# Two-layer cross-attention and feed-forward kernel: order of the first transfers, 28 filler matmuls, first normalisation on VectorE, new turns

## The chip, the cores and the metric

One Trainium2 chip, all 8 cores; each core computes 4 of the 32 sequences, and no core talks to another. The time is that of the slowest core, in microseconds of the device. The profile is of one execution, on the slowest core (core 7), and has the span from the first to the last instruction; the other cores' spans and TensorE clocks are beside it.

## What is computed

The reference, cut to what matters:

```python
x = x + attention(layernorm(x), ctx, L0 weights)      # 16 heads of 16, 77 context rows
x = x + ffn0(layernorm(x))                            # ternary weights, 8-bit activations, conv of 3, silu
x = x + attention(layernorm(x), ctx, L1 weights)
x = x + moe(layernorm(x))                             # 16 experts + 1 shared, top 4 of 16 in 2 of 4 groups
```

`x` is 32 x 256 x 256, `ctx` 32 x 77 x 256, all float32.

## The kernel before

A core's 1,024 rows are two **streams**, 0 and 1, of 512 rows (2 sequences, 4 tiles of 128 rows). Each stream has its own buffers and four PSUM banks A to D. Each of the five engines runs both streams' programs as generators: a program yields between pieces of work, and `merge` resumes program 0 or 1 as the next digit of that engine's string in `TURNS` says. So the order of the work on each engine is fixed in advance; an engine that comes to a piece whose input isn't there waits, and all that is behind it, of both streams, waits too. Names below are stream:step, as 1:q(0) for the query projection of stream 1, layer 0.

Steps of layer 0: `ln` (statistics of x on VectorE with `bn_stats`, x as it lands in two halves; 1/sqrt on GpSimd with a `pow`; before the change also the shift on GpSimd, and the scaling into `xn` on ScalarE, L829), `keys` (context times Wk into bank C, L530; ScalarE copies to `kT`, L816), `kblk` (GpSimd spreads `kT` over heads for two sequences, 4 operations, L1299), `vals` (context times Wv, L541; VectorE adds the bias into `v_keys`, L1081; SyncE stores them to DRAM and loads them back in another layout as `v_rows`, L411 and L416/L417; GpSimd masks them into `vals`, L1311), `xT` (8 transposes of `xn` into A and B, L509; ScalarE copies out), `q` (L573, two banks; ScalarE copies out), then per tile of 128 rows three chunks of scores `sc` (L592; VectorE takes the maximum, L1092, and subtracts it, L1098), the exponent on ScalarE (L783), transposes `pt` (L605) and `av` (L619), and at the end `oT` and `wo`.

The feed-forward weights (4 pieces of 512 KB) are turned ternary while attention runs: VectorE sums each piece's magnitudes (`ternary` 0 to 3, L978), TensorE adds over partitions, and GpSimd and VectorE round. `vals`, `keys` of layer 1 and both streams' feed-forward follow, then layer 1's attention and 17 experts of three-pass matmuls (L732, L746).

First transfers before: on SyncE's queue stream 0's x (2 halves of 256 KB), Wq (256 KB), headmask, stream 1's context and x, rowmask, output bias, Wo. On ScalarE's queue stream 0's context, Wk, ident, the column biases, Wv and the value bias; and, after stream 0's scaling, the feed-forward weights (L770).

A matmul call on float32 operands shows as two MATMUL rows. Transposes show as one.

## Time and profile before

| | us |
|---|---|
| three runs | 369.37, 372.36, 388.42 |
| median of them | 372.36 |
| the profiled execution | 369.66 |
| its span, core 7 (and core 0) | 366.8 |
| spans of the eight cores | 364.8 to 366.8 |

Of the profiled execution's 369.66 us, 2.86 lie outside the span. The page has the busy time of each engine, then the span in 40 slices of 9.17 us with a digit for each tenth; `PEclk` is TensorE's granted clock in the same digits. Rows of the timeline have the start, the length and the instruction, and in brackets how long the engine sat idle before and what released it. A matmul row's own length includes the drain behind it, so that the pace of a group is read from the starts.

### The profile page before, as it was taken

The page shows a single profiled execution, that of the slowest core. Times are in us where ns is not written, and L with a number is a line of the kernel's source. Part 1 is how long each engine was busy: PE and PEld are TensorE (multiplying, and loading weights), DVE is VectorE, ACT ScalarE, POOL GpSimd, SP SyncE. Part 2 cuts the span into 40 slices and gives each one's busy share as a digit, 9 for nine tenths or more (in the row PEclk, how much of TensorE's full clock was granted, in tenths as well). Part 3 has the DMA queues.
Part 4 walks back from the last instruction along what each step waited for, and adds up shares of the span by engine and source line. Part 5 has one row for each costly group of instructions (what it writes and reads, how often), then busy time and mean ns, then how long its engine had stood idle before and what let it go on. Part 6 is the DMA issues. An engine that isn't in the chain of part 4 may idle for free.

```text
span 366.8 us, 5296 instructions; the slowest of 8 cores (364.8 to 366.8 us)
## 1 busy us (share of the span) xinstructions
PE 333.1 (91%) x1924; PEld 268.4 (73%) x1924; DVE 226.1 (62%) x485; ACT 182.8 (50%) x312; POOL 179.5 (49%) x138
## 2 busy tenths in 40 slices
PE   1899999998778658999999989999999999999995
PEld 1555889886446443576889857889888898888885
DVE  3356987676798999686867574554363424425323
ACT  1464445265968624375574654544454434525440
POOL 0379079312445439049100111776786686676591
PEclk9999999999989995999999999999999999999999
DMA  7957000000275000000013003472475452894003
GB/s 193 319 59 164 5 3 0 2 0 2 21 161 146 0 2 0 2 20 25 2 43 130 2 0 97 116 211 86 110 222 159 132 160 65 249 238 76 2 0 114
DMA packets 33444, 30.58 MB, mean 83 GB/s; under 512 B 22354, under 2 KB 25452, under 8 KB 33420
## 3 DMA queue, kind: packets, MB, share of 16 engines
q1 hardware_dynamic: 31620, 27.32, 28.5%
q10 hardware_dynamic: 1800, 2.94, 2.8%
q8 instruction: 15, 0.25, 0.3%
q14 instruction: 9, 0.07, 0.1%
HBM read 28.51 MB, written 1.74 MB: 82 GB/s over the span
## 4 chain that ended last, share of the span: by engine, by line
PE 72%; DVE 15%; ACT 7%; DMA 2%; issue 1%; POOL 1%; ACTq 1%; DVEq 0%; POOLq 0%
PE bank_B L732 12%; PE bank_A L732 12%; PE bank_D L619 7%; PE bank_D L746 7%; PE bank_C L746 7%; PE bank_A L592 4%; PE bank_B L592 4%; PE bank_C L605 4%; PE bank_D L573 2%; PE bank_B L645 2%; DMA att_w<-in_att_w 2%; ACT xn L829 2%; PE bank_C L573 2%; PE bank_D L541 2%; DVE arena L962 2%; DVE am_block L970 2%
## 5 line engine op out<-in xcount | busy, mean ns | idle before, releaser
L1337 POOL TENSOR_TENSOR arena<-arena 128x512 f32<-128x512 f32 x32 | 47.9, 1502 | 26.1 <-ACT arena L910 16.9
L1225 DVE TENSOR_TENSOR w_lo<-raw_w,w_hi 128x768 fp32r<-128x768 f32 x34 | 40.9, 1209 | 31.9 <-ACT w_hi L890 31.8
L1343 POOL TENSOR_TENSOR u_lo<-arena,u_hi 128x512 fp32r<-128x512 f32 x34 | 45.7, 1348 | 26.2 <-ACT u_hi L919 26.2
L1249 DVE TENSOR_TENSOR arena<-arena,bank_B 128x512 f32<-128x512 f32 x34 | 23.1, 686 | 49.5 <-POOL arena L1337 39.4
L1271 POOL TENSOR_TENSOR rstd<-var_eps,neg_half 128x4 f32<-128x4 f32 x8 | 8.1, 1014 | 92.4 <-DVE var_eps L956 92.4
L919 ACT ACTIVATE u_hi<-arena 128x512 fp32r<-128x512 f32 x34 | 21.3, 632 | 60.9 <-DVE arena L1249 58.7
L766 ACT ACTIVATE arena<-bank_C 128x512 f32<-128x512 f32 (+2 forms) x50 | 25.8, 528 | 48.4 <-PE bank_C L605 43.7
L619 PEld LDWEIGHTS bank_D<-vals,arena 128*128 128x128 f32 (+1 forms) x320 | 38.8, 192 | 2.2 <-issue 1.9
L619 PE MATMUL bank_D<-vals,arena 128*128 128x51 f32 (+3 forms) x320 | 39.1, 269 | 0.0
L1328 POOL TENSOR_TENSOR arena<-arena 128x510 f32<-128x510 f32 x16 | 20.7, 1298 | 20.8 <-DVE arena L962 20.8
L890 ACT ACTIVATE w_hi<-raw_w 128x768 fp32r<-128x768 f32 x34 | 28.1, 838 | 2.3 <-PE bank_D L746 2.2
L732 PE MATMUL bank_A<-xmT_hi,w_hi 128*128 128x512 f32 x68 | 27.2, 400 | 0.3 <-ACT arena L910 0.3
L732 PE MATMUL bank_A<-xmT_hi,w_lo 128*128 128x512 f32 x68 | 26.7, 392 | 0.0
L732 PE MATMUL bank_B<-xmT_hi,w_hi 128*128 128x512 f32 x68 | 26.6, 391 | 0.0
L732 PE MATMUL bank_B<-xmT_hi,w_lo 128*128 128x512 f32 x68 | 26.5, 390 | 0.0
L732 PE MATMUL bank_A<-xmT_lo,w_hi 128*128 128x512 f32 x68 | 26.5, 390 | 0.0
L732 PE MATMUL bank_B<-xmT_lo,w_hi 128*128 128x512 f32 x68 | 26.5, 389 | 0.0
L910 ACT ACTIVATE arena<-bank_A 128x512 f32<-128x512 f32 x34 | 19.7, 590 | 12.0 <-PE bank_A L732 12.0
L605 PEld LDWEIGHTS bank_C<-ident,arena 128*128 128x128 f32 (+1 forms) x160 | 19.2, 142 | 8.3 <-ACT arena L766 2.1
L605 PE MATMUL bank_C<-ident,arena 128*128 128x128 f32 (+1 forms) x160 | 25.0, 276 | 0.1
L783 ACT ACTIVATE arena<-arena 128x924 f32<-128x924 f32 (+1 forms) x32 | 21.4, 713 | 1.8 <-DVE arena L1098 1.7
L592 PE MATMUL bank_A<-arena 128*128 128x308 f32 (+2 forms) x64 | 20.8, 435 | 1.6 <-ACT arena L766 1.6
(172 smaller groups left out, 831.7 us busy)
## 6 DMA issues: line engine op xcount, KB each, us to landing
raw_w<-in_moe_w SPq DMA_DIRECT2D x34, 384.0 KB, 4.3
arena<-comb_rows SPq DMA_DIRECT2D x16, 512.0 KB, 6.4
raw_w<-in_ff_w ACTq DMA_DIRECT2D x4, 512.0 KB, 6.9
att_w<-in_att_w SPq DMA_DIRECT2D x6, 256.0 KB, 5.4
xin<-in_x SPq DMA_DIRECT2D x4, 256.0 KB, 7.0
out<-xr SPq DMA_DIRECT2D x4, 256.0 KB, 2.3
v_rows_scratch<-v_keys SPq DMA_DIRECT2D x4, 154.0 KB
v_rows<-v_rows_scratch SPq DMA_DIRECT2D x8, 72.0 KB, 3.0
```

Source lines behind the costliest of these rows:

```text
L592: mm = nc.tensor.matmul(bank[b][:, (lo - h0) * CTX:(hi - h0) * CTX], st.qT[:, o, t * P:(t + 1) * P], st.kblk[:, seq, o, lo - 8 * o:hi - 8 ...
L605: mm = nc.tensor.transpose(bank["C"][0:n, j * P:(j + 1) * P], st.prob[:, t % 2, r:r + n], ident[:])
L619: mm = nc.tensor.matmul(bank["D"][:, lo * VW:(hi + 1) * VW], st.probT[0:n, i, :], st.vals[0:n, t // (T // NB), c, 0:hi - lo + 1, :].rearra ...
L732: mm = nc.tensor.matmul(bank[b][:], w[:, k, :], x[:, k, :], start=j == 0, stop=j == 3 * KD - 1)
L746: mm = nc.tensor.matmul(st.yb[t // 2][:, t % 2 * D:(t % 2 + 1) * D], u[:, n % 2, t * P:(t + 1) * P], st.w2(w, n), start=n == 0 and j == 0 ...
L766: return nc.scalar.activation(out, src, func, **kw).then_inc(st.bank_free[b], 1)
L783: nc.scalar.activation(part, part, ACT.Exp, scale=HD ** -0.5).then_inc(st.p_ready, 1)
L890: nc.scalar.activation(st.w_hi[:, n % SPLIT_SLOTS, :], st.raw[:, n % RAW_SLOTS, :], ACT.Copy).then_inc(st.hi_ready, 1)
L1225: nc.vector.tensor_tensor(st.w_lo[:, n % SPLIT_SLOTS, :], st.raw[:, n % RAW_SLOTS, :], st.w_hi[:, n % SPLIT_SLOTS, :].bitcast(F32), ALU.su ...
L1249: nc.vector.tensor_tensor(st.m_t[:, n % 2, :], st.m_silu[:, n % 2, :], bank["B"][:], ALU.mult).then_inc(bank_free["B"], 1)
L1337: nc.gpsimd.tensor_tensor(st.m_silu[:, n % 2, :], st.m_silu[:, n % 2, :], st.comb_b[:, c % 2, j, :], ALU.mult).then_inc(st.u_ready, 1)
L1343: nc.gpsimd.tensor_tensor(st.u_lo[:, n % 2, :], st.m_t[:, n % 2, :], st.u_hi[:, n % 2, :].bitcast(F32), ALU.subtract).then_inc(st.ulo_read ...
```

## The change

1. **Transfers.** SyncE issues stream 0's x and headmask, waits until the first half of that x has landed, issues Wv, Wq and the value bias (Wv and the value bias were on ScalarE's queue), waits until Wk has landed, and only then issues stream 1's context and x. Rowmask goes to ScalarE's queue. Output bias, Wo and the feed-forward weights with the conv constants go out on SyncE's queue behind stream 1's `v_rows` loads of layer 0.
2. **Filler.** TensorE starts with 28 float32 matmuls of 128 columns, `ones` times `ones`, into a bank of stream 1, as soon as `ones` is set.
3. **First normalisation.** VectorE scales all 4 tiles of each stream from `xin`, with mean and 1/sqrt as per-row scalars; ScalarE has no `ln` of layer 0 any more, and neg_mean and the shift are not computed for it.
4. **`kblk`** may be interrupted between its two sequences.
5. **`q`** goes to banks C, D instead of D, C, and the first chunk of scores waits for bank C's read-out alone, the second for D's.
6. **Steps and turns.** `keys` stands before `ln`, and `xT` before `vals`; all five strings are new.

What the strings make of the beginning, by engine. Before:

```
TensorE: 0:keys 0:vals 0:xT 1:keys 0:q 0:q' 1:vals 0:sc(0,0) 0:sc(0,1) 1:xT 0:sc(0,2) 0:sc(1,0) 1:q 1:q'
         1:sc(0,0) 1:sc(0,1) 0:pt(0,0) 0:sc(1,1) 0:pt(0,1) 1:sc(0,2) 1:sc(1,0) 0:av(0,0) ...
VectorE: 0:bn 0:aggr 0:var 1:bn 1:aggr 0:vals 1:var 1:vals 0:max(0,0) 0:sub(0,0) 0:max(0,1) 0:sub(0,1) 0:max(0,2)
         0:sub(0,2) 0:max(1,0) 0:sub(1,0) 0:ternary0 1:max(0,0) 1:sub(0,0) ...
ScalarE: 0:ln 0:keys 0:xT 0:q 1:ln 1:keys 1:xT 0:exp 1:q 0:exp' 1:q' ...
GpSimd:  0:ln 1:ln 0:kblk 1:kblk 0:vals 0:bias 1:vals ...
```

After:

```
TensorE: filler 0:keys 0:xT 0:vals 0:q 0:q' 1:keys 1:xT 1:vals 1:q 0:sc(0,0) 0:sc(0,1) 0:sc(0,2) 1:q' 1:sc(0,0)
         0:sc(1,0) 0:pt(0,0) 1:sc(0,1) 0:sc(1,1) 0:pt(0,1) 1:sc(0,2) 0:av(0,0) ...
VectorE: 0:bn 0:aggr 0:var 0:norm 0:vals 1:bn 1:aggr 1:var 1:norm 1:vals 0:max(0,0) 0:sub(0,0) 0:max(0,1)
         1:max(0,0) 0:sub(0,1) 0:max(0,2) 1:sub(0,0) 0:sub(0,2) 0:max(1,0) 0:sub(1,0) 1:max(0,1) 1:sub(0,1) 0:ternary0 ...
ScalarE: 0:keys 0:xT(A) 0:xT(B) 1:keys 1:xT(A) 0:q 0:q' 1:xT(B) 1:q 0:exp 1:q' 0:exp' ...
GpSimd:  0:ln 0:kblk-a 1:ln 1:kblk-a 0:kblk-b 0:vals 1:kblk-b 0:bias 1:vals ...
```

In sc, max, sub, pt, av the numbers are tile and part. From the last tiles of layer 0 on, both orders go in nearly the same way: 0:wo(3), 0:keys of layer 1, 0:xsT and the feed-forward steps follow each other as before, with neighbours swapped.

The diff, without the strings:

```diff
--- before.py
+++ after.py
@@ -42,6 +42,7 @@
 BIG = 3.0e38
 TAKEN = 2.0e38
 LAG = 2
+WARMUP = 28
 CHUNK = 2
 CHUNKS = ((0, 6), (6, 6), (12, 4))
 RAW_SLOTS, SPLIT_SLOTS = 3, 3
@@ -93,7 +94,7 @@
                 out.append(("av", layer, t - 1, len(PARTS) - 1))
         return out + [("oT", layer, 1)] + [("wo", layer, t) for t in range(T // 2, T)]
 
-    steps = [("ln", 0), ("keys", 0), ("kblk", 0), ("vals", 0), ("xT", 0), ("q", 0)]
+    steps = [("keys", 0), ("ln", 0), ("kblk", 0), ("xT", 0), ("vals", 0), ("q", 0)]
     steps += attention(0)
     steps += [("lnf",), ("keys", 1), ("vals", 1), ("quant",), ("xsT",)] + [("ffh", m) for m in range(KH + LAG)]
     steps += [("mx",), ("sbc",)] + [("q2", m) for m in range(KH + 1)] + [("w2", 0), ("w2", 1)]
@@ -131,21 +132,21 @@
 
 
 TURNS = {
...
 }
 
 
@@ -415,6 +416,13 @@
                 for b in range(NB):
                     sp.dma_start(st.v_rows[:, b, 0:whole, :], st.v_dram[b, 0:whole * P, :].rearrange("(c p) d -> p c d", p=P)).then_inc(st.v_in, 16)
                 sp.dma_start(st.v_rows[0:ROWS - whole * P, :, whole, :], st.v_dram[:, whole * P:, :].rearrange("b p d -> p b d")).then_inc(st.v_in, 16)
+                if l == 0 and st is streams[-1]:
+                    sp.dma_start(att_brow[:, 0, 1], dram["att_brow"][:, 0, 1]).then_inc(bo_in[0], 16)
+                    sp.dma_start(att_w[:, 0, 3], dram["att_w"][:, 0, 3]).then_inc(att_in[0, 3], 16)
+                    for i in range(FF_PIECES):
+                        sp.dma_start(raw_ff[i], dram["ff_w1" if i < FF_PIECES // 2 else "ff_w2"][:, ff_columns(i)]).then_inc(ff_in[i], 16)
+                    for name, tile in (("conv_w", conv_w), ("conv_b", conv_b)):
+                        sp.dma_start(tile[:], dram[name]).then_inc(conv_in, 16)
 
             def comb_chunk(st, c):
                 if c >= 2:
@@ -428,15 +436,16 @@
 
             load_x(streams[0], 0)
             load_x(streams[0], 1)
-            sp.dma_start(att_w[:, 0, 0], dram["att_w"][:, 0, 0]).then_inc(att_in[0, 0], 16)
             sp.dma_start(headmask[:], dram["headmask"]).then_inc(headmask_in, 16)
+            sp.wait_ge(streams[0].x_in[0], 16)
+            for i in (2, 0):
+                sp.dma_start(att_w[:, 0, i], dram["att_w"][:, 0, i]).then_inc(att_in[0, i], 16)
+            sp.dma_start(att_brow[0:CTX, 0, 0], dram["att_brow"][0:CTX, 0, 0]).then_inc(bv_in[0], 16)
+            sp.wait_ge(att_in[0, 1], 16)
             for st in streams[1:]:
                 sp.dma_start(st.ctxT[:], st.ctx_dram).then_inc(st.ctx_in, 16)
                 load_x(st, 0)
                 load_x(st, 1)
-            sp.dma_start(rowmask[:], dram["rowmask"]).then_inc(rowmask_in, 16)
-            sp.dma_start(att_brow[:, 0, 1], dram["att_brow"][:, 0, 1]).then_inc(bo_in[0], 16)
-            sp.dma_start(att_w[:, 0, 3], dram["att_w"][:, 0, 3]).then_inc(att_in[0, 3], 16)
 
             def program(st):
                 for s in st.steps:
@@ -513,6 +522,10 @@
             def both_read(st, banks, key):
                 for b in banks:
                     pe.wait_ge(st.bank_free[b], st.emptied(b, key))
+
+            pe.wait_ge(dve_setup, 1)
+            for _ in range(WARMUP):
+                nc.tensor.matmul(streams[-1].bank["B"][:, 0:P], ones[:], ones[:], start=True, stop=True)
 
             def program(st):
                 bank, bank_full = st.bank, st.bank_full
@@ -565,7 +578,7 @@
 
                         both_read(st, "AB", ("xT", s[1]))
                         pe.wait_ge(att_in[s[1], 0], 16)
-                        for o, b in enumerate("DC"):
+                        for o, b in enumerate("CD"):
                             if o:
                                 yield
                             claim(st, b, s)
@@ -579,9 +592,9 @@
                         _, l, t, c = s
                         b = "AB"[(3 * t + c) % 2]
                         h0, nh = CHUNKS[c]
-                        if t == 0 and c == 0:
-
-                            both_read(st, "CD", ("q", l))
+                        if t == 0 and c < 2:
+
+                            both_read(st, "CD"[c], ("q", l))
                         if c == 0 and t % (T // NB) == 0:
                             pe.wait_ge(st.kblk_ready, l * NB * KD + (t // (T // NB) + 1) * KD)
                         claim(st, b, s)
@@ -756,20 +769,13 @@
             act.dma_start(att_w[:, 0, 1], dram["att_w"][:, 0, 1]).then_inc(att_in[0, 1], 16)
             act.dma_start(ident[:], dram["ident"]).then_inc(ident_in, 16)
             act.dma_start(att_bcol[:], dram["att_bcol"]).then_inc(bcol_in, 16)
-            act.dma_start(att_w[:, 0, 2], dram["att_w"][:, 0, 2]).then_inc(att_in[0, 2], 16)
-            act.dma_start(att_brow[0:CTX, 0, 0], dram["att_brow"][0:CTX, 0, 0]).then_inc(bv_in[0], 16)
+            act.dma_start(rowmask[:], dram["rowmask"]).then_inc(rowmask_in, 16)
             act.wait_ge(dve_setup, 1)
             nc.scalar.activation(warm[:], neg_half[:], ACT.Identity, scale=1.0).then_inc(act_warm, 1)
 
             def read_out(st, b, key, out, src, func=ACT.Copy, **kw):
                 act.wait_ge(st.bank_full[b], st.filled(b, key))
                 return nc.scalar.activation(out, src, func, **kw).then_inc(st.bank_free[b], 1)
-
-            def load_ffn():
-                for i in range(FF_PIECES):
-                    act.dma_start(raw_ff[i], dram["ff_w1" if i < FF_PIECES // 2 else "ff_w2"][:, ff_columns(i)]).then_inc(ff_in[i], 16)
-                for name, tile in (("conv_w", conv_w), ("conv_b", conv_b)):
-                    act.dma_start(tile[:], dram[name]).then_inc(conv_in, 16)
 
             def exponent(st, l, t):
 
@@ -816,20 +822,14 @@
                             a = nc.scalar.activation(st.kT[:, o, :], bank["C"][:, o * 256:o * 256 + CK], ACT.Identity,
                                                      bias=att_bcol[:, l, 1, o:o + 1])
                         a.then_inc(st.bank_free["C"], 1)
-                    elif what in ("ln", "lnf", "mln"):
+                    elif what in ("ln", "lnf", "mln") and s != ("ln", 0):
 
                         yield
                         ln = LN_INDEX[s]
-                        src = st.xin if s == ("ln", 0) else st.xr
-                        if s == ("ln", 0):
-                            for half in range(2):
-                                act.wait_ge(st.x_in[half], 16)
-                        act.wait_ge(st.rstd_ready, 2 * (ln + 1))
+                        act.wait_ge(st.rstd_ready, 2 * ln + 1)
                         for t in range(T):
-                            nc.scalar.activation(st.xn[:, t, :], src[:, t, :], ACT.Identity, bias=st.shift[:, t:t + 1],
+                            nc.scalar.activation(st.xn[:, t, :], st.xr[:, t, :], ACT.Identity, bias=st.shift[:, t:t + 1],
                                                  scale=st.rstd[:, t:t + 1]).then_inc(st.xn_ready, 1)
-                        if s == ("ln", 0) and st is streams[0]:
-                            load_ffn()
                     elif what == "oT":
                         yield
                         half = slice(2 * s[2] * P, (2 * s[2] + 2) * P)
@@ -842,7 +842,7 @@
                             read_out(st, b, s, st.xnT[:, k, :], bank[b][:])
                     elif what == "q":
                         yield
-                        for o, b in enumerate("DC"):
+                        for o, b in enumerate("CD"):
                             if o:
                                 yield
                             read_out(st, b, s, st.qT[:, o, :], bank[b][:], ACT.Identity, bias=att_bcol[:, s[1], 0, o:o + 1])
@@ -944,7 +944,7 @@
                 for t in tiles:
                     st.links.mark(nc.vector.bn_stats(st.stats[:, t, :], src[:, t, :]))
 
-            def layernorm_stats(st):
+            def layernorm_stats(st, first):
 
                 st.links.wait()
                 for t in range(T):
@@ -952,7 +952,8 @@
                 yield
                 st.links.wait()
 
-                nc.vector.tensor_scalar(st.neg_mean[:], st.mv[:, :, 0], -1.0, None, ALU.mult).then_inc(st.var_ready, 1)
+                if not first:
+                    nc.vector.tensor_scalar(st.neg_mean[:], st.mv[:, :, 0], -1.0, None, ALU.mult).then_inc(st.var_ready, 1)
                 nc.vector.tensor_scalar(st.var_eps[:], st.mv[:, :, 1], EPS, None, ALU.add).then_inc(st.var_ready, 1)
 
             def conv_right(st, m):
@@ -1063,7 +1064,13 @@
                                 dve.wait_ge(st.x_in[half], 16)
                                 tile_stats(st, st.xin, range(half * T // 2, (half + 1) * T // 2))
                             yield
-                        yield from layernorm_stats(st)
+                        yield from layernorm_stats(st, s == ("ln", 0))
+                        if s == ("ln", 0):
+                            yield
+                            dve.wait_ge(st.rstd_ready, 1)
+                            for t in range(T):
+                                nc.vector.tensor_scalar(st.xn[:, t, :], st.xin[:, t, :], st.mv[:, t, 0:1], st.rstd[:, t:t + 1],
+                                                        ALU.subtract, ALU.mult).then_inc(st.xn_ready, 1)
                     elif what == "vals":
                         yield
                         l = s[1]
@@ -1267,10 +1274,11 @@
                     if what in ("ln", "lnf", "mln"):
                         yield
                         ln = LN_INDEX[s]
-                        pool.wait_ge(st.var_ready, 2 * (ln + 1))
+                        pool.wait_ge(st.var_ready, 2 * ln + 1)
                         nc.gpsimd.tensor_tensor(st.rstd[:], st.var_eps[:], neg_half[:], ALU.pow).then_inc(st.rstd_ready, 1)
-                        pool.wait_ge(st.rstd_ready, 2 * ln + 1)
-                        nc.gpsimd.tensor_tensor(st.shift[:], st.neg_mean[:], st.rstd[:], ALU.mult).then_inc(st.rstd_ready, 1)
+                        if ln:
+                            pool.wait_ge(st.rstd_ready, 2 * ln)
+                            nc.gpsimd.tensor_tensor(st.shift[:], st.neg_mean[:], st.rstd[:], ALU.mult).then_inc(st.rstd_ready, 1)
                     elif what == "ternary" and s[1] > FF_PIECES:
 
                         i = s[1] - FF_PIECES - 1
@@ -1295,6 +1303,8 @@
                             pool.wait_ge(st.bank_full["B"], st.filled("B", ("w2", 1)))
                         pool.wait_ge(st.bank_free["C"], st.emptied("C", ("keys", s[1])))
                         for b in range(NB):
+                            if b:
+                                yield
                             for o in range(KD):
                                 nc.gpsimd.tensor_tensor(st.kblk[:, b, o, :, :],
                                                         st.kT[:, o, b * CTX:(b + 1) * CTX].unsqueeze(1).to_broadcast([P, 8, CTX]),
```

## Rows read from the trace of the kernel before

**Rows 1.** The page, parts 1 and 2, core 7: engines, then slices and clock
```profile
PE 333.1 (91%) x1924; PEld 268.4 (73%) x1924; DVE 226.1 (62%) x485; ACT 182.8 (50%) x312; POOL 179.5 (49%) x138
...
PE   1899999998778658999999989999999999999995
...
PEclk9999999999989995999999999999999999999999
```

**Rows 2.** Windows: length, busy us of PE, PEld, DVE, ACT, POOL; PEclk, DMA, GB/s
```profile
31.10:42.00 10.90, 10.90 (x66) 8.47 (x67) 9.68 (x18) 4.76 (x9) 5.39 (x4) 1.00 0.44 119
42.00:76.00 34.00, 34.00 (x248) 30.27 (x247) 26.33 (x61) 16.13 (x31) 19.51 (x11) 1.00 0.00 1
76.00:160.00 84.00, 67.00 (x352) 46.16 (x351) 70.62 (x159) 48.95 (x84) 31.00 (x26) 0.92 0.17 36
...
220.00:366.00 146.00, 142.37 (x818) 124.41 (x818) 63.94 (x92) 62.32 (x100) 92.70 (x66) 1.00 0.46 128
```

**Rows 3.** Timeline of TensorE, core 7: start us, us, instruction, idle before and releaser
```profile
7.46 2.39 PE L530 MATMUL bank_C<-ctxT,att_w 128*128 128x154 f32 x8 [7.46 <-DMA att_w<-in_att_w]
11.41 3.65 PE L541 MATMUL bank_D<-att_w,ctxT 128*77 128x256 f32 x8 [1.56 <-DMA att_w<-in_att_w]
...
15.78 1.22 PE L530 MATMUL bank_C<-ctxT,att_w 128*128 128x154 f32 x8
17.05 1.96 PE L573 MATMUL bank_D<-arena,att_w 128*128 128x512 f32 x4
18.84 1.88 PE L573 MATMUL bank_C<-arena,att_w 128*128 128x512 f32 x4
...
31.10 1.04 PE L592 MATMUL bank_A<-arena 128*128 128x462 f32 x2 [0.78 <-ACT arena L766]
```

**Rows 4.** The same on core 5 (two rows) and core 0 (one row)
```profile
9.58 2.39 PE L530 MATMUL bank_C<-ctxT,att_w 128*128 128x154 f32 x8 [9.58 <-DMA att_w<-in_att_w]
11.77 2.53 PE L541 MATMUL bank_D<-att_w,ctxT 128*77 128x256 f32 x8
...
32.44 1.04 PE L592 MATMUL bank_A<-arena 128*128 128x462 f32 x2 [0.78 <-ACT arena L766]
```

**Rows 5.** Timeline of VectorE and ScalarE, core 7
```profile
7.17 0.75 DVE L945 BATCH_NORM_STATS2 stats<-xin 128x6 f32<-128x256 f32 x2 [1.41 <-DMA xin<-in_x]
...
80.10 1.14 DVE L1145 TENSOR_SCALAR xn<-xn,inv 128x256 f32<-128x256 f32 x4
```

**Rows 6.** Windows of the first 10 us, columns as in Rows 2
```profile
0.00:5.00 5.00, 0.00 (x0) 0.00 (x0) 0.97 (x8) 0.08 (x1) 0.19 (x4) 1.00 0.60 137
5.00:10.00 5.00, 2.39 (x8) 2.04 (x8) 2.13 (x10) 1.41 (x2) 1.16 (x2) 1.00 0.95 262
```

**Rows 7.** Groups of VectorE by line and shape, first 76 us
```profile
L1098 DVE TENSOR_TENSOR arena<-bank_B,mx 128x462 f32<-128x462 f32 x8 | 5.1, 636 | 0.2
...
L1092 DVE TENSOR_REDUCE mx<-bank_A 128x6 f32<-128x462 f32 x8 | 5.1, 632 | 2.8 <-PE bank_A L592 2.8
```

**Rows 8.** Timeline of TensorE, core 7, at 40.8 us
```profile
40.76 1.16 PE L605 MATMUL bank_C<-ident,arena 128*128 128x128 f32 x8
```

**Rows 9.** Timeline of SyncE's queue, core 7
```profile
23.67 3.02 SPq L416 DMA_DIRECT2D v_rows<-v_rows_scratch  x2
...
29.04 0.83 SPq L417 DMA_DIRECT2D v_rows<-v_rows_scratch  x1
29.91 1.86 SPq L461 DMA_DIRECT2D att_w<-in_att_w  x4
```

**Rows 10.** The page, part 6: transfers, KB each, median us to landing
```profile
raw_w<-in_ff_w ACTq DMA_DIRECT2D x4, 512.0 KB, 6.9
...
comb_rows<-arena SPq DMA_DIRECT2D x2, 32.0 KB, 1.6
```

**Rows 11.** Timeline of TensorE, core 7, from 141.9 us
```profile
141.91 3.75 PE L573 MATMUL bank_D<-arena,att_w 128*128 128x512 f32 x4 [1.01 <-ACT arena L766]
145.45 3.16 PE L573 MATMUL bank_C<-arena,att_w 128*128 128x512 f32 x4
```

More of the change, by code:

```diff
@@ L142 @@
-    "dve": "0001101100000000011110101100000001100001100000100000001101011011001011001000111000101110000000100101"
-           "1011110011110100100011011001000010100000011000001011001001001000001110101101101011011111111111111111"
-           "0100000110101010001000000000010101010110101101101111110111100111110110001111010001111011110000000000"
-           "0000111111111111111000001010110010011001001110010101100110101111111010110011000110111011111001000111"
-           "01000100101101110011001001110000000",
@@ L147 @@
-    "pool": "0101001001000000001000000001111111100011011010000100101010001101100100111000011101010110111001111110"
-           "1011100111100000100",
+    "sp": "01010011000011100101100000101110000110011110010111011101100",
+    "pe": "0000011110001100100100001100011110101100001000011011010011001000100010000101100111101011111111101100"
+           "1100000000010010101011011111111100010110000011011000000000000001000111001010100011011111100011101001"
+           "1111010011011101110110011111111011000010001011101110010000100101010100101100101110101010100011100011"
+           "0010011110101101101111110110011111000001100",
@@ new lines @@
+    "act": "0001100110100011001010100100110100100001100101111101110100010000001000010001010011111111111111100000"
+           "0000100000101100010101011010011011100111110011111011111010010010110101001000010100010101010110100011"
+           "0110110100110001101001101001101101011111110101011110110110111111000010001101000000",
+    "dve": "0000011111000100100011010100001001000000100111000100010101110100010011100100000110010101100000010111"
+           "0000111101011110001001100110010010010000000110000001010100110100000011101101101011010111111111111101"
+           "1111000101011000001010000000000101111001000101101111111001011111111011101010110100011110111100000000"
+           "0000001111111111111110000011001000110100111010100110101001101011111100110110110001111111111111100111"
+           "11111000010000000001000000110001000",
@@ L149 @@
+    "pool": "0011001010000000001010000000011111111000011101101001000010101001010010111100100110011001001110110111"
+           "1101011110011100000",
 }
```

8 lines of the change are left out of this document (removed).

## Prediction

> **What bounds the kernel now.** I read the page first. TensorE is busy for 333.1 us of 366.8, 91%, and no other engine above 62%; the slices show it short of full in the first, then around slices 9 to 16, and full from there to the end, at a granted clock of 9 tenths or more nearly everywhere [rows 1]. Then the windows: from 31.1 to 76 us TensorE isn't idle at all, from 76 to 160 it is idle for 17 of 84 us while VectorE is busy for 70.6, and from 220 us on it works 142.4 of 146 [rows 2]. So a microsecond won before 31 us should come out at the end, if the order of work after it stays the same, and a microsecond of new idle time in the stretch from 31 to 76 us is lost for good. What the change touches is the head. There the timeline of TensorE shows the first matmul at 7.46 us, behind the landing of Wk, a gap of 1.56 us behind the landing of Wv, and keys and vals at half pace: 2.39 and 3.65 us, where the same keys take 1.22 for stream 1 [rows 3]. The granted clock is given as 1.00 over these first 10 us [rows 6], yet the pace is that of the lower level, 1.2 GHz; I go by the pace.
>
> **The filler.** A MATMUL row of 154 columns takes (1.22 less a tail of 0.17) / 8 = 0.131 us at the full pace [rows 3], 0.85 ns a column, so one of 128 takes 0.109. 28 calls are 56 such rows: 6.1 us at the full level, 12.2 at the half. `ones` is set at about 1.0 us, so it starts at 1.1. How much of it goes at half pace is bounded by two cores: on core 5 keys and about 3 of the 8 rows of vals were slow (2.53 us, where all fast is 1.89), 3.4 us of work; on core 7 keys and all 8, 5.6 us [rows 3, 4]. That adds half of it, 1.7 to 2.8. The filler ends at W = 1.1 + 6.1 + 1.7 to 2.8 = 8.9 to 10.0; being without a gap, it is nearer to core 5, and I take W = 9.4. From there all is at the full pace. But keys, which now start at 7.46 (core 7) to 9.58 (core 5) [rows 3, 4], will start at 9.4 on every core. The filler takes the place of the wait for Wk.
>
> **The first transfers.** By 7.46 us core 7 had moved 5 x 137 + 2.46 x 262 = 1,330 KB [rows 6]. What now lies ahead of Wk or beside it is x of stream 0 (512), its context (154), Wk itself (256), ident and small ones (92): 1,014 KB, reached at the same rates at 6.3 us. Then stream 0's x is there by then as well, and from landing to the end of the pow it took 7.17 to 9.77, 2.6 us (one `neg_mean` less now); four scalings on VectorE cost 1.14 us [rows 5], less than the four of 0.5 us each on ScalarE. So `xn` is ready at 6.3 + 2.6 + 1.3 = 10.2, and the transposes start at W + 1.05 = 10.45: hidden. Wv and Wq follow at once and land by 8 to 9 us, before W + 1.9. Stream 1's context and x (666 KB) go out at 6.3, behind some 600 KB; at 262 KB a us they land at about 11.5, and are first wanted at W + 4.6 = 14.0. So holding them back costs nothing and gives nothing by itself: its cover is 2.5 us.
> The row for the smallest plain transfer has 1.6 us from issue to landing [rows 10]. The Trainium skill (DMA: Bandwidth & Descriptors, "Anatomy of one DMA") puts a fixed cost of about 2 us on each transfer, most of it the receipt; by that, each of SyncE's two waits would leave a hole of about 2 us, and stream 1's x would land near 13.5, still inside the cover. The trace agrees on the size, with its 1.6.
>
> **The order, from W on, without waits.** Steps cost, by the starts of their rows [rows 3]: keys 1.05, xT 0.9, vals 1.75, q 1.72 a bank, a score chunk of 462 columns 0.86, of 308 0.6. 0:keys, xT, vals, q, q' end at W + 7.1; 1:keys, xT, vals at W + 10.75. Stream 1's x on VectorE: 0:vals is read by W + 4.6, statistics 1.5, aggregate and variance 0.6, pow 1.1, norm 1.2 (first tile 0.4): last tile W + 9.0, in step. **First stall:** 1:q needs xT's bank B read out by ScalarE, which has 1:xT(A), 0:q, 0:q' queued ahead of it, four read-outs of about 0.6: W + 11.8, 1.05 idle. 1:q to W + 13.5; 0:sc(0,0), (0,1) to W + 15.2; (0,2) waits for bank A, 0.6; then 1:q', 1:sc(0,0) end at W + 18.95. **Second stall:** 0:sc(1,0) needs bank B, so 0:sub(0,1), but VectorE has 1:max(0,0) queued ahead of that, which can't start before W + 18.95. Max and sub take 0.64 each [rows 7]: W + 20.3, 1.35 idle, and the chunk ends at W + 21.15 = 30.55. At that point TensorE has done exactly what it had done before at 31.95 on core 7 (31.10 and a chunk [rows 3]) and at 33.3 on core 0 (32.44 [rows 4]): 1.4 and 2.7 us won.
> **Third stall:** 0:pt(0,0) needs the exponent of 0:sub(0,2), now behind 1:sub(0,0): W + 22.4, 1.25 idle. Then work without a gap through 0:av, 0:sc(1,2), 1:sc(1,0), 1:pt(0,0), with one stall of 0.5 at 0:pt(1,0), which ends at W + 31.6. There 1:sc(1,1) and 1:pt(0,1), 1.3 us, are still to do that before were done by 41.4 [rows 8]. So the same work is done at W + 32.9 = 42.3: on core 7 0.9 us lost, on core 0, which ran 1.35 behind, 0.4 won. TensorE had nothing idle there before [rows 2], which is why these stalls count in full.
> The two stalls behind VectorE's order (1.35 and 1.25) rest on durations to a few tenths along a long chain; if they are gone, core 7 comes out 1.7 us ahead and core 0 3.0. I take half of them: 0.4 and 1.7 ahead. All cores now start alike, so the slowest should gain about the mean, 1.0; with W 0.2 later for the spread over eight cores, 0.8.
>
> **Moves that cost nothing.** ScalarE is rid of 8 scalings; it wasn't full, so nothing. GpSimd's halves of `kblk`: the first of stream 1 is ready at about W + 11.5, wanted at W + 18. The feed-forward weights went out at 10.3 to 12 us beside everything else; now they come behind `v_rows`: 1:v_keys at W + 11.8, then the loads, which took SyncE from 23.67 to 29.9, 6.2 us [rows 9], then two issues: the first piece is issued at W + 19 and lands in 6.9 us or less [rows 10], W + 24 to 26, wanted by VectorE at W + 25.1. Tight, worth 0 to 1 us of VectorE's time; the rounding ends well before 76 us, so the later steps don't wait. `v_rows` of stream 0 land at W + 17.5, wanted at W + 25.7. The later turns go as before, and total work on TensorE is the same.
>
> **Sum.** 366.8 - 0.8 = 366.0 of span, plus the 2.86 outside: 368.8. The profiled execution is 369.66, the median of the three runs 372.36, 2.7 above it; my sum goes with the former.
>
> **Rivals.**
> *The head's gain comes out whole.* No stall behind VectorE's order, W = 8.9, and the late cores' 2.7 counts: span 363 to 364.5, time 366 to 367.3. For it: TensorE full from 31 us. Against: the orders themselves. 0.27.
> *The half-paced stretch goes too.* At 141.9 us q takes 6.6 us where it took 3.5 at 17 us [rows 3, 11], with the transposes some 4 us; it follows idle time at the end of the feed-forward. If the new turns fill that, together with the gain above: 361 to 362.5. Nothing in the new order there says so. 0.10. The other way, a second such stretch on the slowest core, adds 3: 371 to 372, 0.10.
> *Slower: stream 1's x comes too late.* SyncE sends it only after Wk; on core 5 Wk landed at 9.58 [rows 4]. If it still does, x of stream 1 lands at 9.6 + 8, about 17.6, past W + 4.6 = 14.0, and every us beyond is a us of idle TensorE, since 1:keys to 1:q now stand ahead of all scores: +3.6, 372.4. It decides for slower by over 2% from a landing at 21.4 on. 0.10, of which 0.04 over 2%.
> *The transfers don't change the start at all*, because the filler sets it: that is part of the likeliest case.
> Likeliest, 367.3 to 370.3: 0.43.
>
> **Range and chances.** From the first rival to the fourth: 363.5 to 372.5. A difference of 2% (7.4 us) is about what a measurement of this kernel can tell from no change. Faster by over 2% needs the half-paced stretch gone and a bit more: 0.13. Slower by over 2%: 0.05. Within: 0.82.
>
> **What the new profile would show.** First keys at 9 to 10 us on all cores, 1.2 us long; if they start at 7 or earlier the filler was sized wrong. x of stream 1 landed before 14 us. 1:sc(0,0) at about W + 18. Idle TensorE ahead of 0:sc(1,0) and 0:pt(0,0), released by VectorE and ScalarE: if it isn't there, the gain is that of the first rival. VectorE's first piece sum not waiting for the transfer. The clock in the windows from 130 to 150 us as before. My forecast is wrong if the stretch from 76 to 160 us changes its length by more than the head moves it.

## The result and the profile after

| | before | after |
|---|---|---|
| median, us | 371.22 (4 runs) | 378.1 (4 runs: 375.18, 375.87, 380.32, 380.36) |
| ratio after / before | | 1.0204 [1.0138, 1.027] |
| profiled execution, us | 369.66 | 380.32 |
| spans of the eight cores, us | 364.8 to 366.8 | 367.7 (core 6) to 378.5 (core 1) |

Slower by 2% (1.4 to 2.7 by the interval), where 368.8 (363.5 to 372.5) was forecast. The profiled execution is one of the two longer ones of after. Executions far above a kernel's fastest, most of them with one die at a lower clock, are left out of the ratios, not of the medians, and where too few are left there is no ratio. The page of after, core 1:

```profile
PE 345.4 (91%) x1980; PEld 282.2 (75%) x1980; DVE 233.7 (62%) x491; ACT 179.6 (47%) x304; POOL 177.9 (47%) x136
...
PE   8696799999977786898999989999999999999995
...
PEclk9899979999988968699999999999999999999999
```

Against [rows 1]: the head is full, with the filler's 8 us of work, but there are holes in slices 2, 4 and 5, and the granted clock has new dips in slices 2, 6 and 15; the 6 in slice 17 is the 5 that before has in slice 16, where layer 1 starts. The cores, 2 us apart before, are now 11 apart:

```profile
core: us from the first to the last instruction, mean granted TensorE clock
core 0: 373.3 us, clock 0.970
core 1: 378.5 us, clock 0.952
...
core 6: 367.7 us, clock 0.974
core 7: 368.9 us, clock 0.979
```

To see where it goes, I read four start times of TensorE on the slowest core and on a good one: first `q`, first `av` of stream 0, first matmul of the feed-forward, first `q` of layer 1.

| us from the span's start | q | av | feed-forward | q of layer 1 | end |
|---|---|---|---|---|---|
| before, core 7 | 17.1 | 35.8 | 87.4 | 141.9 | 366.8 |
| after, core 7 | 13.0 | 36.6 | 90.4 | 144.6 | 368.9 |
| before, core 1 | 16.5 | 35.3 | 86.8 | 141.3 | 366.7 |
| after, core 1 | 18.2 | 40.1 | 97.9 | 154.1 | 378.5 |

Core 7 has 4.0 us in hand at `q` (about 1 of them because 1:keys now comes behind it) and has given them all back at `av`; core 1 never had them. Then both lose in the attention of layer 0, 2.2 us (core 7, 51.6 to 53.8 from `av` to the feed-forward) and 6.3 us (core 1, 51.5 to 57.8). From there on only core 1 loses once more, 1.7 up to layer 1; slices 12, 13 and 15 with clock digits 8, 8 and 6 lie in or next to that stretch, and no run takes it apart. What lies ahead of it has four places, each with its rows.

**Place 1, the scaling.** TensorE's timeline, core 7, then core 1:

```profile
9.37 1.22 PE L543 MATMUL bank_C<-ctxT,att_w 128*128 128x154 f32 x8
10.42 0.27 PE L518 MATMUL bank_A<-ident,xn 128*128 128x128 f32 x1
...
11.29 1.89 PE L554 MATMUL bank_D<-att_w,ctxT 128*77 128x256 f32 x8
13.02 1.88 PE L586 MATMUL bank_C<-arena,att_w 128*128 128x512 f32 x4
```
```profile
9.09 1.22 PE L543 MATMUL bank_C<-ctxT,att_w 128*128 128x154 f32 x8
12.74 0.30 PE L518 MATMUL bank_A<-ident,xn 128*128 128x128 f32 x1 [2.43 <-DVE xn L1072]
...
13.87 0.33 PE L518 MATMUL bank_A<-ident,xn 128*128 128x128 f32 x1 [0.72 <-DVE xn L1072]
...
14.79 3.57 PE L554 MATMUL bank_D<-att_w,ctxT 128*77 128x256 f32 x8
18.15 1.93 PE L586 MATMUL bank_C<-arena,att_w 128*128 128x512 f32 x4
```

Keys start at 8.9 to 9.9 us on all cores and take 1.22 to 1.29: full pace, as in [rows 3] only for stream 1. On core 1 the transposes then wait, and vals behind the gap run at half pace (3.57 for 1.89). VectorE and GpSimd of core 1, then VectorE of core 7:

```profile
8.63 0.75 DVE L945 BATCH_NORM_STATS2 stats<-xin 128x6 f32<-128x256 f32 x2 [2.68 <-DMA xin<-in_x]
...
11.20 3.27 DVE L1072 TENSOR_SCALAR xn<-xin,mv,rstd 128x256 f32<-128x256 f32 x4 [1.19 <-POOL rstd L1278]
```
```profile
11.22 2.44 POOL L1309 TENSOR_TENSOR arena<-kT,headmask 128x616 f32<-128x616 f32 x2
```
```profile
6.67 0.75 DVE L945 BATCH_NORM_STATS2 stats<-xin 128x6 f32<-128x256 f32 x2 [0.52 <-DMA xin<-in_x]
...
9.24 1.38 DVE L1072 TENSOR_SCALAR xn<-xin,mv,rstd 128x256 f32<-128x256 f32 x4 [1.19 <-POOL rstd L1278]
```

The second half of stream 0's x landed 2 us later on core 1, and so the four scalings fell on GpSimd's first half of `kblk` (L1309) and took 3.27 us, not 1.38. Over the eight cores the second half of x landed at 8.92, 8.63, 9.37, 8.94, 7.74, 7.03, 6.92, 6.67; on the first four the scalings took 3.17 to 3.28 us, on the other four 1.38.

**Place 2, the order on VectorE; place 3, the feed-forward weights.** What TensorE of core 1 waited for from 20 to 98 us (us in all, times, the longest):

```profile
PE bank_C L618 <- ACT arena L789: 3.5, 2, 2.6
PE bank_B L605 <- DVE arena L1105: 1.3, 1, 1.3
PE bank_A L646 <- DVE arena L1116: 0.8, 1, 0.8
PE bank_A L605 <- DVE arena L1105: 0.6, 1, 0.6
```

The 1.3 (ahead of 0:sc(1,0)), 0.95 of the first line (ahead of 0:pt(0,0)) and the 0.6 are the forecast's stalls; they stand on every core. 0.8 at `oT` is new on every core, but 0.7 that before waits at `wo` (L645 there, for ScalarE) is gone. The other 2.6 of the first line come from here:

```profile
46.16 1.12 PE L618 MATMUL bank_C<-ident,arena 128*128 128x128 f32 x4 [2.58 <-ACT arena L789]
```
```profile
43.08 1.22 DVE L979 TENSOR_REDUCE wsum<-raw_w 128x1 f32<-128x1024 f32 x1 [3.19 <-DMA raw_w<-in_ff_w]
```
```profile
35.03 4.39 SPq L423 DMA_DIRECT2D raw_w<-in_ff_w  x4
```

VectorE stands for 3.19 us at its first piece sum, waiting for feed-forward weights issued at 35.03, and behind it stand a maximum and a subtraction, then an exponent, then TensorE's transposes. The eight cores waited 0.48 to 3.33 us there.

**Place 4, the lower clock behind gaps.** The windows of core 1, then of core 7 (columns as in [rows 2]):

```profile
44.00:54.00 10.00, 7.84 (x33) 6.24 (x34) 9.12 (x16) 3.73 (x7) 0.00 (x0) 0.66 0.64 203
```
```profile
30.00:38.00 8.00, 7.05 (x30) 5.19 (x31) 3.97 (x8) 3.93 (x6) 8.00 (x6) 0.79 0.87 208
```

In [rows 2] the same part has 1.00. Each of these stretches lies around or behind the waits just shown: on core 7 those of VectorE's order (31.93 us), on core 1 the weights (46.16). The price can be read from the same work on both cores. From 1:pt(0,0) to the end of 1:pt(0,1), core 7 needs 3.6 us (40.77 to 45.05, less a wait of 0.69) at a granted clock of 1.00, core 1 6.4 us (46.16 to 52.55) at 0.51, 2.8 more. The chunks behind 0:pt(0,0), core 7, then core 1:

```profile
32.42 1.69 PE L605 MATMUL bank_B<-arena 128*128 128x154 f32 x4
```
```profile
37.59 0.95 PE L605 MATMUL bank_B<-arena 128*128 128x154 f32 x4
```

Core 7 goes at 0.51 here (32.42 to 35.45) and loses 1.5 us; core 1, behind the same two waits of 1.28 and 0.95, goes at 1.00. So a wait doesn't always bring the lower clock, and which wait brings it isn't shown.

### The profile page after: what moved, and what is told of

It is laid out like the page before. It is cut to its first block, busy times and chain, and to the rows that moved or that the text cites. A ratio compares the mean times of both kernels' runs of the same rounds, so it can differ in the third digit from the quotient of the medians.

```text
span 378.5 us, 5402 instructions; the slowest of 8 cores (367.7 to 378.5 us)
## 1 busy us (share of the span) xinstructions
PE 345.4 (91%) x1980; PEld 282.2 (75%) x1980; DVE 233.7 (62%) x491; ACT 179.6 (47%) x304; POOL 177.9 (47%) x136
## 4 chain that ended last, share of the span: by engine, by line
PE 70%; DVE 13%; ACT 7%; DMA 5%; POOL 1%; issue 1%; SPq 1%; DVEq 0%; ACTq 0%; POOLq 0%
PE bank_A L745 12%; PE bank_B L745 12%; PE bank_D L632 7%; PE bank_D L759 6%; PE bank_C L759 6%; PE bank_C L618 4%; PE bank_A L605 4%; PE bank_B L605 3%; DMA raw_w<-in_ff_w 2%; ACT xn L831 2%; DMA xin<-in_x 2%; PE bank_C L586 2%; PE bank_B L658 2%; PE bank_D L586 1%; DVE am_block L971 1%; PE bank_D L554 1%
## 5 line engine op out<-in xcount | busy, mean ns | idle before, releaser
L1232 DVE TENSOR_TENSOR w_lo<-raw_w,w_hi 128x768 fp32r<-128x768 f32 x34 | 45.6, 1349 | 34.2 <-ACT w_hi L890 34.2
L1347 POOL TENSOR_TENSOR arena<-arena 128x512 f32<-128x512 f32 x32 | 46.7, 1470 | 29.2 <-ACT arena L910 22.5
L618 PEld LDWEIGHTS bank_C<-ident,arena 128*128 128x128 f32 (+1 forms) x160 | 20.3, 147 | 14.2 <-ACT arena L789 7.2
L618 PE MATMUL bank_C<-ident,arena 128*128 128x128 f32 (+1 forms) x160 | 26.1, 285 | 3.9 <-ACT arena L789 3.8
L789 ACT ACTIVATE arena<-arena 128x924 f32<-128x924 f32 (+1 forms) x32 | 21.6, 712 | 11.7 <-DVE arena L1105 11.7
L910 ACT ACTIVATE arena<-bank_A 128x512 f32<-128x512 f32 x34 | 19.5, 590 | 11.7 <-PE bank_A L745 11.5
L605 PE MATMUL bank_A<-arena 128*128 128x308 f32 (+2 forms) x64 | 22.5, 459 | 0.6 <-DVE arena L1105 0.6
```

What stands on the lines that cost most here:

```text
L605: mm = nc.tensor.matmul(bank[b][:, (lo - h0) * CTX:(hi - h0) * CTX], st.qT[:, o, t * P:(t + 1) * P], st.kblk[:, seq, o, lo - 8 * o:hi - 8 ...
L618: mm = nc.tensor.transpose(bank["C"][0:n, j * P:(j + 1) * P], st.prob[:, t % 2, r:r + n], ident[:])
L789: nc.scalar.activation(part, part, ACT.Exp, scale=HD ** -0.5).then_inc(st.p_ready, 1)
L1232: nc.vector.tensor_tensor(st.w_lo[:, n % SPLIT_SLOTS, :], st.raw[:, n % RAW_SLOTS, :], st.w_hi[:, n % SPLIT_SLOTS, :].bitcast(F32), ALU.su ...
L1347: nc.gpsimd.tensor_tensor(st.m_silu[:, n % 2, :], st.m_silu[:, n % 2, :], st.comb_b[:, c % 2, j, :], ALU.mult).then_inc(st.u_ready, 1)
```

## Experiments

**Theory 1**: four separate losses, as above. **Theory 2**: the new turns as a whole cost it. **Theory 3**: the filler or the waits do. The columns are ranges over the eight cores of the profiled execution: landing of the second half of stream 0's x, start of the first q, and start of the feed-forward.

| kernel | ratio to before [95%] | x landed | q | feed-forward |
|---|---|---|---|---|
| before | 1 | 7.1 to 9.3 | 16.5 to 18.4 | 86.8 to 88.7 |
| after | 1.0204 [1.0138, 1.027] | 6.7 to 9.4 | 12.9 to 18.6 | 89.0 to 97.9 |
| e1_ff_early | 1.0151 [1.0101, 1.02] | 9.0 to 9.6 | 16.1 to 19.4 | 91.1 to 95.5 |
| e2_no_filler | 1.0252 [1.0128, 1.0375] | 6.4 to 8.1 | 12.8 to 16.3 | 89.0 to 94.6 |
| e3_no_waits | 1.0312 [1.0225, 1.0398] | 7.3 to 10.0 | 13.3 to 19.9 | 88.0 to 102.2 |
| e4_before_with_filler | 1.0008 [0.9981, 1.0035] | 7.0 to 9.4 | 15.2 to 18.2 | 85.5 to 89.8 |
| e5_swap | none | 6.8 to 9.4 | 12.8 to 18.8 | 88.2 to 101.4 |
| e6_guard | 1.0172 [1.0128, 1.0216] | 6.6 to 9.0 | 12.6 to 15.0 | 87.8 to 95.5 |
| e7_three_mended | 0.999 [0.9968, 1.0012] | 6.8 to 9.9 | 13.6 to 17.5 | 85.6 to 89.6 |
| e8_before_transfers | 1.0075 [1.0052, 1.0097] | 6.5 to 8.4 | 15.1 to 20.0 | 85.3 to 91.8 |
| e9_mended_no_waits | 1.0022 [1.0, 1.0043] | 7.1 to 9.7 | 13.1 to 15.7 | 85.3 to 89.3 |
| e10_mended_no_filler | 1.0058 [1.0035, 1.0082] | 6.5 to 7.9 | 14.6 to 16.1 | 86.7 to 88.2 |
| e11_mended_no_guard | 1.0044 [1.0008, 1.0081] | 6.7 to 9.6 | 12.9 to 19.6 | 85.3 to 91.6 |
| e12_short_late_filler | none | 6.5 to 8.1 | 12.6 to 14.2 | 85.2 to 87.8 (six cores) |

### One part undone or alone: e1 to e4

e1_ff_early moves the feed-forward weights ahead, right behind stream 1's x:

```diff
             for st in streams[1:]:
                 sp.dma_start(st.ctxT[:], st.ctx_dram).then_inc(st.ctx_in, 16)
                 load_x(st, 0)
                 load_x(st, 1)
...
```

(cut: the moved lines, which issue output bias, Wo, the four pieces of feed-forward weights and the conv constants)

> The changed kernel with one part undone: output bias, Wo and the feed-forward weights go out on SyncE's queue right behind stream 1's x instead of behind the value rows. Theory 1 (the weights came too late): VectorE's wait of 0.5 to 3.3 us ahead of the first piece sum is gone on all cores, TensorE's waits between 38 and 46 us fall from 1.4 to 2.6 us to under 0.5, and the time falls by 2 to 4 us against the changed kernel, to 1.010 to 1.015 of the kernel before. Theory 2 (the new turns alone cost the time): no change, ratio about 1.02.

375.85 us. The wait at the first piece sum is gone on every core, and of the waits at L617 0.9 to 1.2 are left, about the part from VectorE's order. In this execution x came late everywhere (9.0 us and later), so the scalings took 3.17 to 3.26 us on seven cores, which may have hidden part of what was won.

e2_no_filler has `WARMUP = 0`:

> The changed kernel without the 28 filler matmuls. Theory 1: keys start when Wk lands, at 7 to 9.5 us, and keys and vals run at half pace (2.4 and 3.5 us); xT can't start before the scaling of x ends, so the first read of q is later than with the filler by 0 to 1.5 us on the cores with an early x, and the time is within 1.5 us of the changed kernel. Theory 3 (the filler is what costs): faster than the changed kernel by 2 us or more.

383.98 us, ratio 1.0252: no faster. First keys at 6.7 to 8.7, first q at 12.8 to 16.3: the start is no later than with the filler, and the loss in layer 0 is still there (89.0 to 94.6). The filler isn't the cause.

e3_no_waits takes out SyncE's two waits:

> The changed kernel without SyncE's two waits in the preamble, the order of the transfers kept. Theory 1: holding the transfers back buys nothing: the second half of stream 0's x lands at 6.7 to 9.5 us as with the waits and as before, stream 1's x lands earlier and isn't waited for, time the same within 1.5 us. If the waits did buy something, x and Wk land 1 us or more later on most cores and the time rises by as much.

383.67 us, ratio 1.0312, where the same within 1.5 us was expected. On cores 1, 3, 4 and 7 x lands at 9.1 to 10.0 and the scalings, begun at 11.7 to 12.6, take 3.2 us. Two cores are nearly as quick as before (spans 367.0 and 368.7), the slowest has 383.0. The waits aren't the cause either. Whether they shield x isn't shown: it had landed by 8.1 us on three cores here and on four in after.

e4_before_with_filler is the kernel before with the 28 matmuls:

> The kernel before, with the 28 filler matmuls alone added. Theory 1: the filler ends at 9 to 10 us, keys start there instead of at 7.1 to 9.7, but run at full pace, as do vals; the first scores start within 1 us of before, and the ratio to the kernel before is 0.997 to 1.004. Theory 3 (the filler is what costs): 1.5 us slower or more, ratio 1.004 to 1.01.

370.51 us, the same within 0.4%. Full pace for the first keys alone buys nothing in the old order.

### The pieces mended one by one: e5, e6

e5_swap changes two digits of VectorE's string, so that 1:max(0,0) and 1:sub(0,0) come behind 0:sub(0,2):

```diff
-    "dve": "0000011111000100100011010100...
+    "dve": "0000011111000000110011010100...
```

> The changed kernel with VectorE's order at 0:sub(0,1), 0:max(0,2), 0:sub(0,2) ahead of 1:max(0,0), 1:sub(0,0). Theory 1 (four separate losses, VectorE's order one of them, 2.2 us): the idle 1.3 us ahead of 0:sc(1,0) and 0.95 ahead of 0:pt(0,0) are gone, but the feed-forward weights land no sooner, so that VectorE's wait at its first piece sum grows by what is won; net 0.5 to 2 us off, 376 to 378. Theory 2 (the new order as a whole costs the time, not these two places): 378 as before. Theory 3 (no one place, the noise of the landings): anything, with no change in the two rows.

381.71 us median (375.83 to 383.13), no ratio, where 376 to 378 was expected. Both waits are gone, as Theory 1 has it; but the piece sum is now reached sooner and waits longer, more than I had expected. Core 7 (span 377.9), VectorE's timeline, then TensorE's waits from 20 to 98 us:

```profile
44.58 1.22 DVE L979 TENSOR_REDUCE wsum<-raw_w 128x1 f32<-128x1024 f32 x1 [6.84 <-DMA raw_w<-in_ff_w]
```
```profile
PE bank_C L618 <- ACT arena L789: 6.7, 1, 6.7
PE bank_A L646 <- DVE arena L1116: 0.8, 1, 0.8
```

The 4.8 us of the slowest core of after (3.5 and 1.3) have become 6.7 in one piece. While the transfer is late, mending the order gives nothing.

e6_guard lets GpSimd start `kblk` of layer 0 only when VectorE has scaled:

```diff
                         if s[1] == 0:
                             pool.wait_ge(headmask_in, N_HEADMASK)
+                            pool.wait_ge(st.xn_ready, T)
```

> The changed kernel, with GpSimd starting the spread of the keys of layer 0 only when VectorE has scaled all four tiles. Theory 1: the four scalings take 1.4 us on every core (3.2 to 3.3 on cores 0 to 3 now), the first q starts at 14.5 or sooner on all cores (16.7 to 18.6 on four of them now), nothing else waits for the spread until the scores; 2 to 4 us off the slowest core, 374 to 376. Theory 2: the scalings get short but the end stays at 378. If the scalings stay at 3.2, it was not GpSimd that slowed them.

376.8 us, just above the 374 to 376. The scalings take 1.38 us on all eight cores, whatever the landing, and q starts by 15.0 everywhere. Core 5, the slowest:

```profile
10.78 1.38 DVE L1072 TENSOR_SCALAR xn<-xin,mv,rstd 128x256 f32<-128x256 f32 x4 [1.19 <-POOL rstd L1278]
...
39.33 1.22 DVE L979 TENSOR_REDUCE wsum<-raw_w 128x1 f32<-128x1024 f32 x1 [3.40 <-DMA raw_w<-in_ff_w]
```

It was GpSimd that had slowed VectorE. On this core the weights are as late as ever, and cost most of what is left.

### Together: e7, and e9, e10, e11 from it

e7_three_mended joins the three edits:

> All three: the feed-forward weights right behind stream 1's x, VectorE's order as in e5_swap, the spread held back as in e6_guard. Theory 1: idle at the exponents and at the first piece sum gone, scalings 1.4 us on all cores; e1_ff_early at 375.9 less 4 to 6: 370 to 372, the kernel before again or a little under it. Theory 2: the order of later turns costs 3 to 5 us that stay: 374 to 376.

370.24 us, ratio 0.999: the whole 2% is back, with the turns of all other steps left as the change has them. Theory 2 in its size is out: by it 374 to 376 were due. What TensorE of core 7 waited for most from 20 to 98 us:

```profile
PE bank_C L695 <- ACT arena L805: 2.7, 2, 2.0
PE bank_A L645 <- DVE arena L1115: 0.8, 1, 0.8
PE bank_C L617 <- ACT arena L788: 0.7, 1, 0.7
PE bank_A L604 <- DVE arena L1104: 0.6, 1, 0.6
```

On cores 4 to 7 av starts at 32.8 to 33.1, 2.8 to 3.9 us ahead of the same cores before, and the feed-forward at 85.6 to 85.9, 1.5 to 2.6 ahead; they end at 364.5 to 366.7, before at 365.5 to 366.8. On core 1, whose x landed at 9.9, the feed-forward starts at 89.6, 2.8 behind before. It is this core, and core 0, that end last (368.8 and 368.7; before 366.7 and 366.8).

Nor does the head's gain last on the good cores: core 6, 2.6 us ahead at the feed-forward, ends 0.9 behind before, cores 5 and 7 end 0.1 ahead, and only core 4 keeps 1.3 of 2.1. Where it goes isn't followed to its end. In layer 1's attention one wait stands on all eight cores of after and of this kernel and on none of before (core 5, TensorE's waits from 86 to 225 us), while one of 0.8 (L592 of before) is gone:

```profile
PE bank_D L631 <- DVE arena L1115: 1.2, 1, 1.2
```

On core 6 the granted clock from 135 to 150 us, around the start of layer 1, is 0.66, where before has 0.89; on the other three it is as before. So behind the feed-forward's start 0.8 to 3.5 us are lost on these cores, and no run tells turns from clock there.

Each part taken away from e7_three_mended:

> e7_three_mended without SyncE's two waits. If the waits are worth something once the rest is mended, x of stream 0 lands later on more cores (9 us and later), the first q starts at 18 us and later there, and the time goes up by 2 to 6 us, 372 to 376. If they are worth nothing: 370 as e7_three_mended.

> e7_three_mended without the filler. Theory 1: no worth in the filler, since the first q waits for x and its scaling, not for the filler: 370 as with it. Rival: without it keys and vals of stream 0 run at half pace and the transposes start late, 1 to 2 us more on the cores whose x is early: 371 to 372.

> e7_three_mended without the hold on GpSimd (the feed-forward weights early and VectorE's order alone). Theory 1: on cores whose x lands at 8.6 us or later the scalings take 3.2 us again and q starts at 17 to 19; 2 to 4 us more than e7_three_mended, 372 to 374. If the time stays at 370, the overlap costs nothing that counts.

Without the waits 370.37: they are worth 0.3% at most, as the two intervals overlap, and not the 2 us or more that late landings were to cost; q starts by 15.7 everywhere though x landed as late as 9.7. Without the filler 372.38: the rival was right, with keys and vals at half pace (2.39 and 3.62 us on core 1) it is 0.7% longer here, where in the old order the filler gave nothing. Without the hold on GpSimd 371.87: 0.5% (the intervals just touch), the low end of the 2 to 4 us, with q at 16.1 to 19.6 on the four cores where the scalings took 3.2 again, two of them with landings ahead of the 8.6 expected (7.8 and 8.3). No run takes the order or the early weights away from e7_three_mended, so their shares in it stay open.

### The transfers alone, and a late filler: e8, e12

e8_before_transfers gives the kernel before the filler and the change's first transfers:

> The kernel before with the filler and the change's first transfers (both waits of SyncE, Wv and Wq behind the first one, rowmask on ScalarE's queue), its turns, ScalarE's scaling and the early feed-forward weights kept. Theory 1: the transfers alone cost nothing, 370 to 372. Rival: they make x of either stream late, and the old order suffers from it as the new one: 373 to 378.

373.5 us, ratio 1.0075: not free, and just inside the rival's 373 to 378, but not by a late x of stream 0: its q starts at 18.3 to 20.0 on four cores (0, 3, 4, 7), though x had landed by 8.4. Core 7, ScalarE's queue and engine:

```profile
12.36 2.67 ACTq L777 DMA_DIRECT2D raw_w<-in_ff_w  x1
...
15.06 1.45 ACTq L777 DMA_DIRECT2D raw_w<-in_ff_w  x1
...
17.48 0.69 ACTq L779 DMA_DIRECT2D conv_b<-in_conv_b  x1
18.28 0.67 ACT L823 ACTIVATE kT<-bank_C,att_bcol 128x154 f32<-128x154 f32 x2 [4.79 <-issue]
```

ScalarE issues the feed-forward weights itself, one issue takes 2.67 us, and its read-outs stand behind them for 4.79 (3.6 to 4.8 on the four late cores, 1.5 to 2.6 on the others). The change moves these issues to SyncE; that part of it was sound, only too far back in the queue.

e12_short_late_filler has 10 matmuls, started when the first half of x has landed:

```diff
+            pe.wait_ge(streams[0].x_in[0], 16)
-WARMUP = 28
+WARMUP = 10
```

> e7_three_mended with 10 filler matmuls in place of 28, and these only once the first half of stream 0's x has landed. In the runs without the filler and with both waits x had landed by 8.1 us on all 16 cores; with the filler only on 18 of 40, the others at 8.2 to 9.9. If the filler's own work delays the transfers: x by 8.1 us on all cores again, the first q by 14 to 15, time 367 to 370. If it is chance: landings to 9.9 as with 28, 370 to 372.

x landed by 8.1 us on all eight cores, keys started at 8.7 to 9.9, q at 12.6 to 14.2, on no core later than that. The ten matmuls don't always give full pace: keys took 1.22 to 1.99. Its time stays open, with 371.36 the one execution of five that counts. In the profiled one six cores have 364.4 to 367.1 (cores 4 and 5 377.2 and 378.1), where e7_three_mended has 364.5 to 368.8.

## Why the prediction was wrong

It had TensorE's head right on a core with an early x. It had x of stream 0 too early, the scalings and the weights' lateness too cheap, and no cost for a lower clock behind the gaps.

- **The filler**: right. It ended in time for keys at 8.9 to 9.9 (9.4 forecast, 8.9 to 10.0), at full pace on all cores.
- **"Then stream 0's x is there by then as well", at 6.3 us**: the step that failed first. I divided the kilobytes by the rates of one core [rows 6] and took the last to land at that time; it landed at 6.7 to 9.4. The old profile showed the spread in the chunk rows of cores 7 and 0 [rows 3, 4], and I used it only to say that all cores would start alike.
- **The order up to 0:pt(0,0)**: right on core 7. It starts at 31.93, where the sum has W + 22.4 = 31.8.
- **"Then work without a gap"**: wrong. With all of both stalls, core 7 was to be 0.9 us behind before at the end of 1:pt(0,1), 42.3 us. It got there at 45.05, and is 3.6 behind at the piece sums' matmuls (49.16, before 45.55). 1.5 of the difference is the stretch at half pace from 32.42 on, 0.7 a wait at 1:pt(0,0) that the late weights pass on. The 0.8 that core 7 is late at `av` doesn't measure this: before had 1:sc(1,0) done by then, after hadn't.
- **"Four scalings on VectorE cost 1.14 us", "hidden"**: right where they run alone (1.38), 3.2 where GpSimd's `kblk` runs beside them. I took the price from a row where GpSimd wasn't asked about, and the new order puts the two side by side. The Trainium skill (SBUF — State Buffer, "SBUF: two separate sides") has it that VectorE, in a mode that uses the port pair it shares with GpSimd, and GpSimd lock each other out: the one that starts first gets the pair for its whole instruction, and the other fully blocks. The trace agrees on the length: on core 1 the first scaling alone takes 1.39 us, the length of one `kblk` operation (1.22) and a little, and e6_guard takes it away. It doesn't settle who was first (11.20 for VectorE, 11.22 for GpSimd).
- **The stalls behind VectorE's order (1.35 and 1.25)**: there on all cores, 1.3 and 0.95. "I take half of them" was wrong: 2.2 came, 1.3 was in the sum.
- **The feed-forward weights, "tight, worth 0 to 1 us of VectorE's time"**: the mis-sized term of the sum, which has nothing for it. 0.48 to 3.33 us on VectorE, up to 2.6 of it passed on to TensorE through the exponents, in a stretch where I had said that any idle time is lost. I had worked out both times (landing W + 24 to 26, wanted W + 25.1), and gave the lateness no place among the rivals. On core 7 the first piece was issued at W + 21.4, not W + 19, and landed at W + 28.3, and it is worse where vals were late, since the weights stand behind the `v_rows` loads.
- **"The later turns go as before"**: nearly, by the waits: 0.8 us at `oT` for 0.7 at `wo`, and 1.2 for 0.8 in layer 1's attention. Not by the clock: there are new stretches at a lower clock behind the gaps in layer 0, which I had allowed for only as a rival at the end of the feed-forward. With it falls the premise that a microsecond won before 31 us comes out at the end: e7_three_mended is 1.5 to 2.6 ahead at the feed-forward on four cores and keeps 1.3 on one of them and next to nothing on the others.
- **"The slowest should gain about the mean"**: wrong in principle. On core 7 the span grew by 2.1; the time is that of core 1, 11.8: 4.8 up to av (place 1, and the order), 6.3 up to the feed-forward (2.6 weights, 0.8 `oT`, 2.8 at half pace from 46.16 on), 1.7 up to layer 1, and 1.0 regained after that. The slowest core was one whose x landed at 8.2 us or later in each profile with these turns and 28 fillers.
- **The rivals**: "slower" was tied to stream 1's x, which was there when VectorE came to it (13.9 to 14.7 us on cores 4 to 7, 17.7 and later on the others), with no wait of VectorE for it. The loss came through stream 0's x, the weights and the clock.
- **The 2 us that stand beside the 1.6 for SyncE's waits**: the Trainium skill (DMA: Bandwidth & Descriptors, "Anatomy of one DMA — SWDGE (gpsimd) path") gives them for transfers that GpSimd issues, and these are SyncE's. The sum doesn't use them.
- **Two slips that change nothing**: stream 1's x, by the working's own rate, lands at 11.1 us, not 11.5 (1,266 KB at 262 a us from 6.3 on), and `xn` is reckoned with 1.3 us for the scalings where 1.14 stands beside it.

What stays open: why x lands late on some cores. With the 28 matmuls from 1 us on and SyncE's waits, it had landed by 8.1 us on 27 of 56 cores (seven kernels, e8 among them; 20 of 48 without it, where my expectation of e12 has a miscounted 18 of 40); with no such filler and the same waits, on 24 of 24 (e2, e10, e12, one execution each; the 8.1 was picked afterwards). That the filler's work delays the transfers fits these. It doesn't fit the old order, where x had landed by 8.1 on four cores of eight both without the filler (before) and with it (e4). No run shows by what way, and on which cores it falls changes from run to run.

## What to carry to other kernels

When work is moved to VectorE, ask what GpSimd does in those very microseconds; the price from a quiet stretch isn't the price there. Where a transfer is moved back in a queue, compare landing and need to the microsecond on the latest core, not the mean one, and follow the engine's wait through what is queued behind it to the engine that sets the end. Mend the late transfer first: as e5_swap shows, an order mended ahead of it only makes the same wait longer, while the three edits together gave back 2.1%. Each alone gave 0.5% (weights), 0.3% (hold on GpSimd), neither of them clear of the noise, and nothing (order).
